# A DLRM tower on eight cores: w2 asked for behind the first rows and split over tiles 0 to 2

### What does this kernel compute?

```python
e = stack([tbl_f[ids[:, f]] for f in range(39)], axis=1)      # (512, 39, 16)
x1 = relu(einsum('bhd,bmd,shm->bsd', e,  e, W1) + b1)         # W1 (128, 39, 39)
x2 = relu(einsum('bhd,bmd,shm->bsd', x1, e, W2) + b2)         # W2 (128, 128, 39)
z = concatenate([x1.sum(-1), x2.sum(-1)], axis=-1)            # (512, 256)
h = relu(concatenate([z, dense_ctx], 1) @ W_top1 + b_top1)    # 272 -> 512
h = relu(h @ W_top2 + b_top2)                                 # 512 -> 256
y = h @ W_top3                                                # 256 -> 1
```

### What was edited?

The chunks of w2 are issued by SyncE instead of ScalarE, once the three gathers of unit 0 have landed, in the order chunk 0, 1, unit 1's stores, chunk 2, unit 1's factors, chunks 3, 4. `SPLIT_FROM` tells for each chunk the first tile that uses it split: tiles before that use it plain, tile 1 thus chunks 2 to 4 and tile 2 chunk 4; x1 of units 0 to 2 is kept unsplit in SBUF (`x1_held`). The ten gathers of units 3 and 4 go out in tiles 0 and 1 (2, 1, 1, 1 behind the additions of each) instead of one behind each addition. The MLP weights are issued behind unit 4's factors instead of unit 3's. Before the last tile is summed, only the dense part of the MLP's first layer runs; the part with p1 runs behind that sum. There are 12 first warm-up matmuls instead of 7, one more after the third layout matmul, and only one pair in the tail. VectorE folds w1 ahead of masking the first rows.

```diff
-    PLAIN = [tile == 0 for tile in range(TILES)]
-    HI_AT = [(0, 1), (0, 2), (0, 3), (0, 5), (0, 7)]
-    LO_W2_AT = [(0, 1), (0, 3), (0, 5), (1, 0), (1, 1)]
+    SPLIT_FROM = [1, 1, 2, 2, 3]
+    HI_AT = [None, (0, 3), (0, 7), (1, 3), (1, 8)]
+    LO_W2_AT = [None, (0, 6), (1, 8), (2, 2), (2, 6)]
+    HELD = [UNIT_START[u] < max(SPLIT_FROM) for u in range(UNITS)]
+    LATE_GATHERS = [(2, 1, 1, 1)] * 2
...
-    WARM_UPS = (7, 1, 1, 0)
-    WARM_TAIL = (2, 2)
+    WARM_UPS = (12, 1, 1, 1)
+    WARM_TAIL = 2
...
# sync
-            for u in range(1, UNITS):
+            def load_w2(c):
+                sp.dma_start(w2[:, w2_chunks[c]], w2_t[:, w2_chunks[c]]).then_inc(w2_in[c], 16)
+
+            sp.wait_ge(first_rows[FIRST_GATHERS - 1], 16)
+            load_w2(0)
+            load_w2(1)
+            stores = store_rows(1)
+            load_w2(2)
+            spread_factors(1, stores)
+            load_w2(3)
+            load_w2(4)
+            for u in range(2, UNITS):
                 spread_factors(u, store_rows(u))
-                if u == 3:
+                if u == UNITS - 1:
                     sp.dma_start(dense[:], dense_t).then_inc(mlp_in, 16)
...
# gpsimd
                     add_products(tile, j)
-                    if later:
-                        gather(*later.pop(0))
+                    for _ in range(LATE_GATHERS[tile][j] if tile < len(LATE_GATHERS) else 0):
+                        gather(*next(later))
...
# tensor
-                if t == 0 and u:
+                if t == 0 and u and HELD[u - 1]:
+                    pe.wait_ge(x1_done, u)
+                elif t == 0 and u:
                     pe.wait_ge(p1_done, u)
-                    if u > 1:
-                        pe.wait_ge(lo_done, u - 1)
+                    pe.wait_ge(lo_done, u - 1)
...
-            def mlp_early():
+            def mlp_dense():
...
                 for c in range(C1):
-                    cols = slice(c * P, (c + 1) * P)
-                    nc.tensor.matmul(h1_ps[c], wt1_dense[:, cols], dense[:], start=(c % HALF == 0), stop=False,
+                    nc.tensor.matmul(h1_ps[c], wt1_dense[:, c * P:(c + 1) * P], dense[:], start=(c % HALF == 0),
+                                     stop=False, skip_group_check=True)
+
+            def mlp():
+                for c in range(C1):
+                    nc.tensor.matmul(h1_ps[c], wt1[:, 0, c * P:(c + 1) * P], p1_t[:], start=False, stop=False,
                                      skip_group_check=True)
-                    nc.tensor.matmul(h1_ps[c], wt1[:, 0, cols], p1_t[:], start=False, stop=False,
-                                     skip_group_check=True)
-
-            def mlp():
+                pe.wait_ge(p2_done, TILES)
+                for c in range(C1):
+                    nc.tensor.matmul(h1_ps[c], wt1[:, 1, c * P:(c + 1) * P], p2_t[:], start=False, stop=True,
+                                     skip_group_check=True).then_inc(h1_full, 1)
                 for c in range(C2):
                     nc.tensor.matmul(h2_ps[:, c * BATCH:(c + 1) * BATCH], bt2[:, c * P:(c + 1) * P],
                                      warm[0:1, 0:BATCH], start=(c == 0), stop=False, skip_group_check=True)
-                warm_up(WARM_TAIL[0], idle_ps)
-                pe.wait_ge(p2_done, TILES)
...
                 for g, n in groups:
-                    if PLAIN[tile]:
-                        pe.wait_ge(w2_in[GM * g * S // CHUNK], 16)
+                    c = GM * g * S // CHUNK
+                    if tile < SPLIT_FROM[c]:
+                        if tile == 0:
+                            pe.wait_ge(w2_in[c], 16)
                         pe.wait_ge(x1_done, u + 1)
                         layer2_plain(tile, g, n)
                     else:
-                        if tile == 1:
-                            pe.wait_ge(w2_lo_set, GM * g * S // CHUNK + 1)
+                        if tile == UNIT_START[u] and g == 0:
+                            pe.wait_ge(hi_done, u)
+                        if tile == SPLIT_FROM[c]:
+                            pe.wait_ge(w2_lo_set, c + 1)
                         layer2_upper(tile, g, n)
...
-            mlp_early()
+            mlp_dense()
             sum_tile(LAST)
             mlp()
...
# scalar
             act.dma_start(w1[:], w1_both).then_inc(w1_in, 16)
-            for c in range(len(w2_chunks)):
-                act.dma_start(w2[:, w2_chunks[c]], w2_t[:, w2_chunks[c]]).then_inc(w2_in[c], 16)
             act.wait_ge(near_full, 1)
             nc.scalar.copy(near[0][:], near_ps[0:KR, 0:P]).then_inc(near_set, 1)
             copy_x0(0)
+            split_hi(0)
             act.wait_ge(b1_in, 16)
             relu_x1(0)
...
# vector
+            dve.wait_ge(w1_in, 16)
+            nc.vector.tensor_tensor(w1s[:], w1[:, 0], w1[:, 1], ALU.add).then_inc(w1_fold, 1)
             for j in range(FIRST_GATHERS):
                 dve.wait_ge(first_rows[j], 16)
...
-            dve.wait_ge(w1_in, 16)
-            nc.vector.tensor_tensor(w1s[:], w1[:, 0], w1[:, 1], ALU.add).then_inc(w1_fold, 1)
             for t in range(KT):
                 multiply_pairs(0, t)
+            split_w2_lo(0)
```

More of the change, by code:

```diff
@@ L90, in build_tower @@
     P1_AT = 1
-    PLAIN = [tile == 0 for tile in range(TILES)]
-    HI_AT = [(0, 1), (0, 2), (0, 3), (0, 5), (0, 7)]
-    LO_W2_AT = [(0, 1), (0, 3), (0, 5), (1, 0), (1, 1)]
+    SPLIT_FROM = [1, 1, 2, 2, 3]
+    HI_AT = [None, (0, 3), (0, 7), (1, 3), (1, 8)]
+    LO_W2_AT = [None, (0, 6), (1, 8), (2, 2), (2, 6)]
+    HELD = [UNIT_START[u] < max(SPLIT_FROM) for u in range(UNITS)]
+    HELD_TILES = sum(n for n, held in zip(UNIT_TILES, HELD) if held)
+    LATE_GATHERS = [(2, 1, 1, 1)] * 2
     FOLD_AT, X2_AT, P2_AT = 6, 7, 9
@@ L145, in build_tower @@
         b2c = sb("b2c", [S, 1])
-        x1_first = sb("x1_first", [S, P])
+        x1_held = sb("x1_held", [S, HELD_TILES * P])
         x1_hi = sb("x1_hi", [S, NS], F32R)
@@ L240, in unit_batch, with x1_of @@
             return slice(UNIT_START[u] * TB, (UNIT_START[u] + UNIT_TILES[u]) * TB)
+        def x1_of(u):
+            return x1_held[:, unit_cols(u)] if HELD[u] else x1_ps[:, 0:UNIT_TILES[u] * P]
         def early_gathers(u):
@@ L335, in _ @@
                     gather(u, j)
-            later = [(u, j) for u in range(3, UNITS) for j in range(SHAPES[u][2])]
+            later = iter([(u, j) for u in range(3, UNITS) for j in range(SHAPES[u][2])])
             for tile in range(TILES):
@@ L407, in layer2_plain @@
                 wait_bank(tile, g, at)
-                nc.tensor.matmul(out, x1_first[:, tile * P:(tile + 1) * P], w2[:, cols], start=True, stop=True
+                nc.tensor.matmul(out, x1_held[:, tile * P:(tile + 1) * P], w2[:, cols], start=True, stop=True
                                  ).then_inc(yv_full if KINDS[tile][g] == "V" else ya_full, 1)
@@ L457, in mlp @@
                                      warm[0:1, 0:BATCH], start=(c == 0), stop=False, skip_group_check=True)
-                warm_up(WARM_TAIL[0], idle_ps)
-                pe.wait_ge(p2_done, TILES)
-                for c in range(C1):
-                    nc.tensor.matmul(h1_ps[c], wt1[:, 1, c * P:(c + 1) * P], p2_t[:],
-                                     start=False, stop=True, skip_group_check=True).then_inc(h1_full, 1)
                 for k in range(C1):
@@ L472, in mlp @@
                 last.then_inc(h2_full, 1)
-                warm_up(WARM_TAIL[1], idle_ps)
+                warm_up(WARM_TAIL, idle_ps)
                 pe.wait_ge(h2_set, 1)
@@ L489, in _ @@
                 u = UNIT_OF[tile]
-                if tile == UNIT_START[u]:
-                    if PLAIN[tile]:
-                        pe.wait_ge(x1_done, u + 1)
[L493 to L497, removed]
-                        pe.wait_ge(w2_in[GM * g * S // CHUNK], 16)
+                for g, n in groups:
+                    c = GM * g * S // CHUNK
+                    if tile < SPLIT_FROM[c]:
+                        if tile == 0:
+                            pe.wait_ge(w2_in[c], 16)
+                        pe.wait_ge(x1_done, u + 1)
                         layer2_plain(tile, g, n)
                     else:
-                        if tile == 1:
-                            pe.wait_ge(w2_lo_set, GM * g * S // CHUNK + 1)
+                        if tile == UNIT_START[u] and g == 0:
+                            pe.wait_ge(hi_done, u)
+                        if tile == SPLIT_FROM[c]:
+                            pe.wait_ge(w2_lo_set, c + 1)
                         layer2_upper(tile, g, n)
@@ L538, in relu_x1 @@
                 out = x1_ps[:, 0:UNIT_TILES[u] * P]
[L539 to L543, removed]
+                if u:
+                    nc.scalar.activation(x1_hi[:, unit_cols(u)], out, ACT.Relu, bias=b1c[:]).then_inc(hi_done, 1)
+                nc.scalar.activation(x1_held[:, unit_cols(u)] if HELD[u] else out, out, ACT.Relu, bias=b1c[:]
+                                     ).then_inc(x1_done, 1)
```

(7 more changed lines are left out.)

### What does the profiler show before the change?

The page is one execution under the profiler, slowest core; times in us unless marked ns, Lnnn a source line. Parts: engine busy times, 40 slices in busy tenths (PEclk is TensorE's granted clock), DMA queues, the critical chain, the costliest instruction groups (busy, mean ns, idle before and its releaser), DMA issues.

```text
span 119.8 us, 1588 instructions; the slowest of 8 cores (113.5 to 119.8 us)
## 1 busy us (share of the span) xinstructions
PE 103.5 (86%) x450; PEld 79.2 (66%) x450; DVE 65.5 (55%) x209; ACT 59.2 (49%) x195; POOL 64.7 (54%) x60
## 2 busy tenths in 40 slices
PE   6940889899919849897949999999999999999994
PEld 5720679734216437684827888788888888887893
DVE  0100514008995965644429956759947787766010
ACT  0040000148986530537861749686649697884100
POOL 1777870001999561686397416769536779780000
PEclk9997555559999995999999999999999999999999
DMA  4599970611530100049972103610000000000000
GB/s 48 110 236 289 333 256 4 161 25 16 202 113 3 16 8 8 9 78 215 178 183 59 20 1 90 200 41 0 0 3 0 3 5 0 0 0 0 0 0 0
DMA packets 10813, 8.72 MB, mean 73 GB/s; under 512 B 4931, under 2 KB 9732, under 8 KB 10805
## 3 DMA queue, kind: packets, MB, share of 16 engines
q1 hardware_dynamic: 9278, 5.05, 18.8%
q10 hardware_dynamic: 855, 3.42, 9.6%
q0 software_dynamic: 672, 0.17, 1.5%
HBM read 8.40 MB, written 0.23 MB: 72 GB/s over the span
## 4 chain that ended last, share of the span: by engine, by line
PE 59%; DMA 15%; issue 9%; DVE 5%; ACT 4%; ACTq 4%; SPq 1%; POOL 1%; DVEq 0%; POOLq 0%
DMA far<-x_scratch 10%; PE x_ps L385 10%; PE yv L416 6%; PE ya L416 5%; PE ya L421 5%; PE ya L417 5%; PE yv L417 5%; PE yv L421 5%; PE x_bank L426 4%; ACTq L572 3%; DVE w_lo L660 2%; PE ya L408 2%; PE ya L364 2%; DMA rows<-table,ids_sb 2%; PE yv L408 2%
## 5 line engine op out<-in xcount | busy, mean ns | idle before, releaser
L553 ACT ACTIVATE prod<-ya,x 128x128 f32<-128x128 f32 x160 | 45.7, 374 | 26.3 <-PE ya L421 20.9
L648 DVE SCALAR_TENSOR_TENSOR vacc<-yv,x,vacc 128x128 f32<-128x128 f32 x136 | 38.8, 344 | 14.8 <-PE yv L421 12.8
L328 POOL TENSOR_TENSOR pacc<-pacc,prod 128x512 f32<-128x512 f32 x22 | 28.3, 1287 | 12.7 <-ACT prod L553 11.6
L308 POOL DMA_INDIRECT rows<-table,ids_sb x21 | 22.7, 1082 | 4.8 <-issue 3.2
L385 PE MATMUL x_ps<-far,w1s 120*128 120x256 f32 (+1 forms) x70 | 18.9, 386 | 6.9 <-DVE far L616 6.9
L325 POOL TENSOR_TENSOR pacc<-prod 128x512 f32<-128x512 f32 x8 | 10.3, 1290 | 22.4 <-ACT prod L553 22.4
L385 PEld LDWEIGHTS x_ps<-far,w1s 120*128 120x128 f32 x70 | 13.0, 225 | 11.7 <-DVE far L616 9.7
L416 PE MATMUL ya<-w_hi,x_hi 128*128 128x512 f32 x35 | 16.4, 468 | 0.6 <-ACT x_hi L542 0.6
L416 PE MATMUL yv<-w_hi,x_hi 128*128 128x512 f32 (+1 forms) x35 | 15.9, 454 | 0.0
L421 PE MATMUL ya<-w_hi,x_lo 128*128 128x512 f32 x35 | 14.1, 402 | 0.0
L417 PE MATMUL ya<-w_lo,x_hi 128*128 128x512 f32 x35 | 14.1, 402 | 0.0
(11 more groups left out here) (71 smaller groups left out, 103.2 us busy)
## 6 DMA issues: line engine op xcount, KB each, us to landing
far<-x_scratch SPq DMA_DIRECT2D x9, 280.0 KB
w<-w_t ACTq DMA_DIRECT2D x4, 512.0 KB
wt<-w_top SPq DMA_DIRECT2D x2, 512.0 KB
w<-w_both ACTq DMA_DIRECT2D x1, 840.0 KB, 7.8
w<-w_t ACTq DMA_DIRECT2D x1, 448.0 KB
far<-x_scratch SPq DMA_DIRECT2D x3, 140.0 KB
near<-x_scratch SPq DMA_DIRECT2D x3, 120.0 KB
rows<-table,ids_sb POOLq DMA_INDIRECT x21, 3.1
```

The costliest lines, as they stand in the source:

```text
L308: nc.gpsimd.indirect_dma_start(out=rows[u][0:n, j * D:(j + 1) * D], out_offset=None, in_=table, in_offset=bass.IndirectOffsetOnAxis(ap=ids ...
L328: nc.gpsimd.tensor_tensor(out, out, pr[:, j + 1, :], ALU.add).then_inc(added, 1)
L553: last = nc.scalar.activation(prod[:, tile % PROD_BUFS, k, j * S:(j + 1) * S], bank[:, j * S:(j + 1) * S], ACT.Copy, scale=x0_scalar(tile, ...
L648: nc.vector.scalar_tensor_tensor(out=half, in0=bank[:, j * S:(j + 1) * S], scalar=x0_scalar(tile, GM * g + j), in1=half, op0=ALU.mult, op1 ...
```

### How long did it take before?

| | us |
|---|---|
| median of 3 runs | 123.39 (122.52 to 124.06) |
| the profiled execution, slowest core | 121.61 |
| span of its slowest core (core 0) | 119.8 |
| spans of the eight cores | 113.5 to 119.8 |
| busy in the span: TensorE matmul | 103.5 (86%) |
| VectorE, ScalarE, GpSimd | 65.5, 59.2, 64.7 |

### Did it help?

Faster: a run takes 4.6% less time than it did.

| | before | changed |
|---|---|---|
| median, us | 123.05 (122.52 to 124.06, 4 runs) | 117.59 (117.07 to 118.31, 4 runs) |
| ratio | | 0.954, 95% interval 0.946 to 0.963 |
| span of the slowest core in the profile | 119.8 (core 0) | 115.2 (core 7) |
| median span of the eight cores | 118.7 | 112.7 |

The page after, slowest core. In the first 21 slices TensorE is busy for less than half of two, against five before; the clock still falls to half there, and it falls again in the last two slices.

What follows compares the result with a forecast made beforehand. Transfers and a half-speed TensorE were taken to bound the kernel before about 50 us, a nearly gapless TensorE behind. Terms of -6.5, -2.5, -1.5 and -1 us sum to -11.5: 123.4 to about 112 us, range 107 to 118.

Steps and rivals of the forecast that it cites:

- The front: Start to layer 1: w2 behind the gathers brings third rows 4 us sooner, warm-ups give back about 2.5 us; -6.5 us.
- what is won early stays won: Whole kernel: behind about 50 us TensorE is busy almost without a gap, so early gains are kept to the end.
- The strongest way to the other side: Front and tile 0: w2, asked for some 6 us later on a shared queue, pays back the front gain; 124 us, slower 0.03.
- Tiles 0 and 1: Splits spread over tiles 0 to 2 give 3 us, full clock about 1, plain groups cost 1.4; net -2.5 us.
- Sooner gathers and later MLP weights: Unit 3's factors take 11.63 us to land beside the MLP weights, TensorE loses some 2 us; the change gives -1.5 us.
- The tail: Around the last sum: four pairs of 0.36 us move behind it and replace idle warm-ups; -1 us.

### Why the time fell, and where the prediction was right and wrong

The measured 117.59 us against 123.05 lies in the stated range of 107 to 118 us and on the side that was forecast, but near the range's slow end: 5.5 us were gained and 11.5 forecast. The main cause of the measured gain is not where the forecast put it. It is that the rows of units 3 and 4 are gathered sooner and the MLP weights asked for later: about half of the gain, 2.7 us, with the w2 splits where they stood before (120.19 us with these two edits back, 117.49 with them), and 7.0 us with the splits in their new places, where the whole gain hangs on them (124.55 against 117.59). With only the gathers put back the kernel took 123.18, with only the weights 120.15. The second cause is the tail, 1.4 us on a core that keeps its clock. The new place of w2 and the new split schedule, each put back alone, changed the total by under 0.2 us. The some 1.4 us that are left were not traced to one edit: the longer warm-up and the fold of w1 ahead of the masks were not tried alone.

**The chain of the gathers.** In the kernel before, unit 3's fifth and last gather stood behind GpSimd's first addition for tile 1, and the stores, the factors and the pairs stood behind that gather. Core 0 of the kernel before, timeline:

```profile
42.94 1.27 POOL L325 TENSOR_TENSOR pacc<-prod 128x512 f32<-128x512 f32 x1 [2.14 <-ACT prod L553]
44.35 0.96 POOL L308 DMA_INDIRECT rows<-table,ids_sb  x1
...
46.83 0.38 SPq L270 DMA_DIRECT2D x_scratch<-rows  x1
...
49.48 2.15 SPq L280 DMA_DIRECT2D far<-x_scratch  x3
```

Core 0 of the changed kernel: that gather goes 5.6 us sooner, ahead of tile 1's first addition, and the factors are asked for 5.7 us sooner. Of the 5.6, 3.2 are the earlier start (39.74 against 42.94 for the same addition), and the rest is the new order.

```profile
38.76 0.96 POOL L328 DMA_INDIRECT rows<-table,ids_sb  x1 [0.16 <-issue]
39.74 1.29 POOL L345 TENSOR_TENSOR pacc<-prod 128x512 f32<-128x512 f32 x1
41.15 0.38 SPq L279 DMA_DIRECT2D x_scratch<-rows  x1
...
43.80 1.34 SPq L289 DMA_DIRECT2D far<-x_scratch  x3
```

With the gathers late again, part of what tiles 0 and 1 gain is lost inside tile 0 and the rest waited away at factors: at unit 3's with the weights back too (tile 2 13.1 to 17.0 us instead of 10.7), mostly at unit 4's without (tiles 4 to 6 up to 29.5 us instead of 25.2).

**The front, forecast 6.5 us.** This step failed, twice over. The forecast had the third rows ready near 9.5 us and the idle gap of TensorE filled by more warm-ups, so that layout and layer 1 run at full clock. Measured, x1 is ready at 21.6 us instead of 22.7 (medians of the cores). The third rows were there at 10.3 to 12.0 us on the eight cores (when SyncE, which waits for them, went on), although w2 was not yet asked for: w1 was, and it landed at 9.7 to 11.5. The last mask was done at 11.6 us instead of 13.1 (medians), 1.5 us sooner where 4 were forecast. That the masks stand behind the fold of w1, which I had read in the diff and not priced, held the last one by 0.6 to 0.9 us on top, an estimate from its end, the arrival of its rows and the 0.28 us of a mask. The warm-ups ended at 8.2 us on the slowest core, 4.8 us before the layout could start, and on six of eight cores the layout and layer 1 took 5.7 to 8.4 us, against 4.2 at full clock. One added warm-up pair even stood in the way: behind the third layout matmul it holds TensorE past ScalarE's copy. Core 0 of the kernel before, and core 7 of the changed one, both at half clock:

```profile
15.92 0.27 ACT L574 COPY near<-near_ps 120x128 f32<-120x128 f32 x1 [7.41 <-issue]
16.24 2.91 PE L364 MATMUL ya<-near,spread_sb 40*120 40x128 f32 x12 [0.35 <-ACT near L574]
```

```profile
16.50 1.22 PE L367 MATMUL x_ps<-warm 128*128 128x256 f32 x2
16.61 0.27 ACT L589 COPY near<-near_ps 120x128 f32<-120x128 f32 x1 [11.95 <-PE near_ps L374]
17.65 2.91 PE L384 MATMUL ya<-near,spread_sb 40*120 40x128 f32 x12
```

The next matmul comes 1.04 us behind the copy's start instead of 0.32, and on cores at half clock the way from the copy to x1 takes 7.8 us and more instead of 7.1. Nor was the front worth what it gave: with w2 asked for at once x1 was ready 1.2 us later and the kernel took 117.43 us, and with 20 first warm-ups instead of 12 the cores whose x1 was ready at 18 to 19 us spent it in tiles 0 and 1, which took up to 16.3 and 19.2 us instead of 11.7 and 15.6, on waits for w2 and for factors. The step's premise, that what is won early stays won, was the second error: it holds behind 60 us, where the page of the changed kernel shows TensorE busy for 90% or more of every slice but the last, and only in part ahead of it. The strongest way to the other side that the prediction named was that w2 comes late, so that ScalarE's first split holds back x1, tile 0 waits for w2's later chunks and the clock falls again. Its waits and its clock are real where x1 is early: core 3 of the changed kernel had x1 at 17.6 us, TensorE waited 3.83 us for w2, the clock fell to half and tile 0 took 17.3 us. It ate gains and did not turn them. The split did not hold back x1: on core 7 it ended 2.2 us before the ReLU, which waited for TensorE.

**Tiles 0 and 1, forecast 2.5 us.** Measured 2.5, but the agreement is in part luck, since the reason was at most partly right. The forecast gave it to the splits spread over three tiles. With the old split schedule in the changed kernel tiles 0 and 1 took 0.8 us more, tiles 2 and 3 0.3 less, and the kernel took 117.49 us, no slower. The forecast had no term for the rest. Some 1.1 us of tile 0 is a collision that the paired gathers removed: a split took 2.36 us when a GpSimd addition started with it, and 1.21 us when a gather stood there instead (tile 0 took 12.5 us and more with the gathers back, against 11.4 at the least). The Trainium skill, SBUF — State Buffer, section "SBUF: two separate sides", says that a VectorE instruction with two SBUF inputs and a GpSimd instruction that reads SBUF contend for a shared pair of ports, and that the one that starts second is blocked for the whole of the other. The trace agrees: the addition started 0.01 us ahead, 1.27 us of addition and 1.21 of split make 2.48, and the split was recorded at 2.36.

**Sooner gathers and later MLP weights, forecast 1.5 us.** The right mechanism, the wrong size: with both edits put back, the kernel took 7.0 us more. I took what TensorE lost to unit 3's factors in the old kernel and left out tile 0, where the gathers' places end the collision. Their worth depends on what else is there: with the old splits they are worth 2.7 us (120.19 to 117.49), with the new ones 7.0, since the new schedule has put two splits of w2 behind unit 3's pairs on VectorE, and late factors then hold TensorE for 4.0 us on four of eight cores, and its clock falls to half (core 7). The new split schedule is by itself worth nothing where factors are early and costs 4.4 us where they are late (120.19 to 124.55).

**The tail, forecast 1.0 us.** The mechanism is borne out as a whole, at 1.4 us (16.9 to 15.5 us from the last tile's first product to the end); the moved p1 part and the fewer warm-ups were not tried apart. The kernel before with only this part of the change had tails of 15.5 to 15.6 us on the three cores that kept the clock, and tiles 1 to 6 as before. On the slowest core of the changed kernel, core 7, the tail is 17.0 us all the same: its clock is half from 110 us, as its windows show, where core 4 keeps the full clock and is done at 112.

```profile
108.00:110.00 2.00, 2.00 (x18) 1.87 (x17) 0.29 (x1) 0.28 (x1) 0.00 (x0) 1.00 0.00 0
110.00:112.00 2.00, 2.00 (x12) 2.00 (x12) 0.02 (x1) 0.00 (x0) 0.00 (x0) 0.54 0.00 0
```

What stays open: with the splits as before, tile 1 takes 16.0 us with late gathers and 15.2 with sooner ones. In the kernel before, the clock fell there (0.61 and 0.54 from 44 to 48 us on core 0, where TensorE had worked 0.34 of the 2 us before), and with the sooner gathers it did not, though TensorE had worked only 0.03 of 2 us (core 4, 40 to 42 us); what tips it was not tried.

### What carries over to other kernels?

Price an early gain by the next wait behind it, not by itself: follow each later transfer back to what releases it (here a gather that stood behind another engine's addition), since that chain decides whether the gain is kept. Before moving work on an in-order engine, look at what it will stand behind; a split that TensorE needs, placed behind a transfer that may be late, turns a wait of one engine into a wait of two and a fallen clock. And cut the trace of every core at marks that both kernels have: here the totals of one core could not tell causes of 1 us apart, and the stages could, to 0.1 us.

### What did the runs show of the hardware?

A GpSimd gather that starts while VectorE works with two SBUF inputs is lengthened too: on core 4 of the changed kernel it took 1.75 us beside a split that ended at 32.02 us, against 0.96 alone, and 1.77 in the kernel with the gathers back. The overlap of 0.93 us added to 0.96 makes 1.89. All eight cores of the changed kernel have one such gather, of 1.75 to 1.78 us.

With eight more warm-up pairs at the start, the work behind them did not start alike on all cores: on four cores the layout was copied at 13.7 to 14.6 us, on the other four at 18.8 to 19.8, with nothing in the profile that names what was waited for.
